# The last layer norm of a two-layer decoder, moved from a loop of its own into the last pass over the experts

### What is the reference?

```python
def _layernorm(x, axis=-1, eps=1e-05):
    m = jnp.mean(x, axis=axis, keepdims=True)
    v = jnp.var(x, axis=axis, keepdims=True)
    return (x - m) / jnp.sqrt(v + eps)

def _L1_ffn_ref(...):
    ...                       # topk_idx, topk_w: eight experts of each token, their weights
    g = jnp.einsum('th,eih->eti', x, expert_gate)
    u = jnp.einsum('th,eih->eti', x, expert_up)
    outs = jnp.einsum('eti,ehi->eth', jax.nn.silu(g) * u, expert_down)
    ...
    final = (gathered * topk_w[:, :, None]).sum(1)
    shared = _mlp(residuals, shared_gate, shared_up, shared_down)
    return final.reshape(orig_shape) + shared
...
x = _layernorm(x + _L1_ffn_ref(x, ...), axis=-1)
```

### Which lines change?

The statistics of a group are taken directly from `acc` behind the group's last additions, in the second half of the last pass. The group is normalised in place in `acc`, one step later, and SyncE stores it from there. GpSimd's power for a group stands between its subtractions of the same pass. The loops of VectorE and GpSimd behind the last pass, the copy to `rr`, the output buffer `y` and the wait for earlier stores are dropped.

```diff
@@ sp_phase4
-            with sp.Fori(0, NG) as g:
+            for g in range(NG):
                 sp.wait_ge(*four_ln["out"](g, 1))
-                sp.dma_start(rows(out, g, TILES), y[:, :, :]).then_inc(stored4.sem, 16)
+                sp.dma_start(rows(out, g, TILES), acc[:, g * TILES:(g + 1) * TILES, :]).then_inc(stored4.sem, 16)
             sp.wait_ge(*stored4(NG - 1, 16))
@@ dve_phase4, body
+                def norm_group(g):
+                    group = acc[:, g * TILES:(g + 1) * TILES, :]
+                    dve.wait_ge(*four_ln["rstd"](g, 1))
+                    dve_normalise(dve, group, group).then_inc(four_ln["out"].sem, 1)
+
+                def settle(g):
+                    if g >= 1:
+                        norm_group(g - 1)
+                    dve.wait_ge(*four["added"](it, NG + g + 1))
+                    dve_stats(dve, acc[:, g * TILES:(g + 1) * TILES, :], four_ln["var"])
+
+                if final:
+                    restart(dve, dve_chain)
                 for n in range(STEPS):
                     if first and n + 2 < NG:
                         group_low(n + 2)
                     hidden(n)
                     if n >= BEHIND or not first:
                         add(n - BEHIND)
+                    if final and n - BEHIND >= NG:
+                        settle(n - BEHIND - NG)
                 if final:
                     for n in range(STEPS - BEHIND, STEPS):
                         add(n)
+                        settle(n - NG)
+                    norm_group(NG - 1)
@@ dve_phase4
             expert_loop(dve, body)
-            dve.wait_ge(*four["added"](ITERATIONS - 1, STEPS))
-            with dve.Fori(0, NG) as g:
-                restart(dve, dve_chain)
-                link(dve, dve_chain, dve.tensor_copy(rr[:, :, :], acc[:, bass.ds(g * TILES, TILES), :]))
-                dve_stats(dve, rr, four_ln["var"])
-                dve.wait_ge(*four_ln["rstd"](g, 1))
-                dve.wait_ge(*stored4(g, 0))
-                dve_normalise(dve, y, rr).then_inc(four_ln["out"].sem, 1)
-                dve.wait_ge(*four_ln["out"](g, 1))
@@ pool_phase4, body
                     if want and not (final and want[0]):
                         expert_low(it + want[0], want[1])
+                    if final and n - BEHIND >= NG:
+                        pool_rstd(pool, n - BEHIND - NG, four_ln["var"], four_ln["rstd"])
+                if final:
+                    for g in range(NG - BEHIND, NG):
+                        pool_rstd(pool, g, four_ln["var"], four_ln["rstd"])
@@ pool_phase4
-            with pool.Fori(0, NG) as g:
-                pool_rstd(pool, g, four_ln["var"], four_ln["rstd"])
```

### Where does the old version spend its time?

The page is one execution under the profiler, slowest core; times in us unless marked ns, Lnnn a source line. Parts: engine busy times, 40 slices in busy tenths (PEclk is TensorE's granted clock), DMA queues, the critical chain, the costliest instruction groups (busy, mean ns, idle before and its releaser), DMA issues.

```text
span 4532.5 us, 65649 instructions
## 1 busy us (share of the span) xinstructions
PE 3762.8 (83%) x23808; PEld 2978.4 (66%) x23808; DVE 2369.1 (52%) x5180; ACT 1389.3 (31%) x2643; POOL 723.0 (16%) x598
## 2 busy tenths in 40 slices
PE   5777777776789988998998777768759999999995
PEld 3555555554566666676676565555558888888884
DVE  4554455453365555556555334544455555555556
ACT  1333332232234333333432222222223333333331
POOL 0000000000111111111111000000023333333332
PEclk8888888887889998998998877766679999999997
DMA  3112212203665766676575110111030000000001
GB/s 96 29 27 46 46 37 46 46 22 121 136 179 131 155 188 162 145 186 176 134 161 160 57 43 29 48 34 34 10 107 11 10 14 10 14 10 10 14 7 38
DMA packets 155526, 332.32 MB, mean 73 GB/s; under 512 B 21290, under 2 KB 67370, under 8 KB 147250
## 3 DMA queue, kind: packets, MB, share of 16 engines
q1 hardware_dynamic: 155442, 331.19, 28.1%
HBM read 259.28 MB, written 71.86 MB: 73 GB/s over the span
## 4 chain that ended last, share of the span: by engine, by line
issue 49%; PE 38%; DVE 5%; POOL 5%; ACT 2%; DMA 1%; SPq 1%; POOLq 0%; DVEq 0%; ACTq 0%
PE PS L2170 16%; PE PS L2181 8%; PE PS L1530 2%; PE PS L1653 1%; PE PS L1633 1%; POOL rstd L455 1%; PE PS L1628 1%; PE PS L419 1%; POOL k_low L1316 1%; POOL xb L1333 1%; PE PS L1535 1%; POOL xb L1325 1%; POOL q_low L1316 1%; PE PS L1136 1%; PE PS L1512 1%
## 5 line engine op out<-in xcount | busy, mean ns | idle before, releaser
L386 DVE TENSOR_REDUCE neg_max<-PS 128x4 f32<-128x1024 f32 (+1 forms) x384 | 431.8, 1131 | 264.8 <-PE PS L210 261.9
L359 ACT ACTIVATE prob<-PS 128x512 f32<-128x512 f32 (+1 forms) x768 | 389.9, 560 | 351.5 <-PE PS L238 350.9
L2252 DVE SCALAR_TENSOR_TENSOR acc<-PS,route,acc 128x256 f32<-128x256 f32 x1088 | 451.2, 477 | 52.5 <-PE PS L2181 47.5
L2293 POOL TENSOR_TENSOR h_low<-hidden_t,h_high 128x512 fp32r<-128x512 f32 x272 | 352.4, 1296 | 737.0 <-ACT h_high L2218 737.0
L455 POOL TENSOR_TENSOR rstd<-var_eps,minus_half 128x2 f32<-128x2 f32 (+1 forms) x128 | 95.8, 748 | 2340.8 <-DVE var_eps L442 2340.8
L2170 PE MATMUL PS<-x_high,w_high 128*128 128x512 f32 x1088 | 427.5, 393 | 28.0 <-DVEq L2271 28.0
L2170 PE MATMUL PS<-x_low,w_high 128*128 128x512 f32 x1088 | 427.0, 393 | 0.0
L2170 PE MATMUL PS<-x_high,w_low 128*128 128x512 f32 x1088 | 423.7, 389 | 0.0
L2243 DVE TENSOR_TENSOR hidden_t<-silu_g,PS 128x512 f32<-128x512 f32 x272 | 187.2, 688 | 434.3 <-ACT silu_g L2216 434.3
L2216 ACT ACTIVATE silu_g<-PS 128x512 f32<-128x512 f32 x272 | 162.8, 599 | 552.8 <-PE PS L2170 552.8
L2181 PE MATMUL PS<-w_high,h_low 128*128 128x256 f32 x1088 | 307.9, 283 | 0.0
(11 more groups left out here) (329 smaller groups left out, 6961.6 us busy)
## 6 DMA issues: line engine op xcount, KB each, us to landing
w_down<-in_f_down SPq DMA_DIRECT2D x32, 1408.0 KB, 9.7
w_up<-in_f_up SPq DMA_DIRECT2D x32, 1028.0 KB, 10.3
w_qkv<-in_f_qkv SPq DMA_DIRECT2D x32, 898.0 KB, 12.0
stacked_k<-scratch_k_high SPq DMA_DIRECT2D x96, 256.0 KB, 14.6
w_out<-in_f_out SPq DMA_DIRECT2D x32, 640.0 KB, 14.5
stacked_q<-scratch_q_high SPq DMA_DIRECT2D x64, 256.0 KB, 8.0
w_expert<-in_experts SPq DMA_DIRECT2D x34, 384.0 KB, 3.0
stacked_k<-scratch_k_low SPq DMA_DIRECT2D x48, 256.0 KB, 20.5
```

Source lines behind the costliest of these rows:

```text
L359: act.activation(prob[:, n % PROBS, :, 0:win], src, ACT.Exp, scale=scale).then_inc(a["exp"].sem, 1)
L386: dve.tensor_reduce(neg_max[:, h:h + 2, :].rearrange("p h q -> p (h q)"), src, AX.X, ALU.max, negate=True).then_inc(a["max"].sem, 1)
L2252: last = dve.scalar_tensor_tensor(out=acc[:, tile, :], in0=PS[:, 4 + 2 * (n % 2) + t // 2, (t % 2) * DIM:(t % 2 + 1) * DIM], scalar=route4 ...
L2293: pool.tensor_tensor(h_low[:, n % SLOTS, :], hidden_t[:, n % 2, :], h_high[:, n % SLOTS, :].bitcast(F32), ALU.subtract).then_inc(four["low ...
```

### How long did it take before?

| | |
|---|---|
| Median of 3 runs | 4551.62 us (4542.18 to 4554.33) |
| Profiled execution, its time | 4534.67 us |
| Profiled execution, its span | 4532.5 us |
| TensorE matmul busy | 3762.8 us (83%) |
| VectorE busy | 2369.1 us (52%) |
| ScalarE busy | 1389.3 us (31%) |
| GpSimd busy | 723.0 us (16%) |
| Mean granted TensorE clock | 0.869 |

### What was predicted before the run?

TensorE paced the last passes, then VectorE from the last pass's eleventh step. Late product, three groups, last power, normalisation and store ended at about 4507 us against 4532.5, 25.5 less; forecast 4526 us, range 4511 to 4541.

### Did it help?

Faster: a run takes 0.62% less time than it did.

| | before | after |
|---|---|---|
| Median | 4551.62 us (4542.18 to 4556.42, 5 runs) | 4520.49 us (4513.74 to 4525.83, 5 runs) |
| Ratio, 95% interval | | 0.9938 (0.9923 to 0.9954) |
| Profiled execution, its time | 4534.67 us | 4513.74 us |
| Profiled execution, its span | 4532.5 us | 4511.8 us |
| VectorE busy | 2369.1 us | 2363.7 us |

The kernel became faster by 31.1 us in the medians; the ratio, which is not the quotient of the two medians, makes it 28 us, and its interval 21 to 35 us. The two profiled executions differ by 20.7 us, and that number has to be taken apart before it is used, since parts of the kernel that the change doesn't touch took different times in them. A landmark does it: ScalarE splits each expert's weights (`w_high`), for the first time at the start of the last stage and for the last time in step 4 of the last pass, ahead of everything that the change moves.

What follows compares the result with a forecast made beforehand.

Steps and rivals of the forecast that it cites:

- the loop stands alone on the path, and that copy and waits go with it: Behind the last additions: only the eight-turn normalising loop fills 51.1 us; loop, copy and all power waits but the last go.
- the store of the one output buffer is no limit: Normalising loop behind the last pass: the prediction named no wait for the output buffer's store among what the change removes.
- the work does not fit in VectorE's slack: Last pass: statistics 2.03 us and normalisation 1.38 us exceed 1.72 us of slack; VectorE sets the pace from the eleventh step.
- the prediction's sum: From the added step times to the span's end: about 4507 us against 4532.5, 25.5 us less.
- VectorE's full step in the pass: Last pass: product 0.81, additions 1.66, normalisation 1.38, statistics 2.03, some 0.3 between; 6.15 us, 1.97 more than before.
- The first group's statistics: Last pass, first group: its statistics exceed VectorE's slack by 0.5 us.
- the last hidden product: End of the last pass, four full steps after the first group's statistics: starts 8.4 us late, at 4483.6 us.
- The three groups behind the last product: Behind the last hidden product: three groups of additions, normalisation and statistics at 5.35 us each.
- The last wait, normalisation and store: End of the kernel: power with its waits 1.2 us, last normalisation 1.4 us, last store 3.8 us as before.
- idle some 2 us in each step: TensorE in the last pass: idles some 2 us per step once VectorE sets the pace; its clock was expected to hold.
- The loss of 10 us: TensorE in the last pass: at half clock, a step of 8.4 us would give back about 10 us.
- The way to the other side: Clock falls in gaps, GpSimd's power delays low halves, repeated runs come out high: 4555 us; slower by over 0.3%: 0.03.

### Why was the prediction right, and what it missed in size?

The main cause of the measured gain of 31 us (ratio 0.9938, 0.9923 to 0.9954) is the serial tail. Behind the last additions stood eight turns of a loop at 5.94 us each, in which VectorE worked and waited alone, and the change took away about 20 us of it by its form (no copy, no loop, no waits for the power but the last) and 9.5 us by its place beside TensorE's steps. All of this is seen in one stretch, from the last split of expert weights to the end of the span: 106.2 us before, 76.3 us with the change.

The turn of the loop before, from VectorE's timeline, is 5.94 us from one normalisation to the next (the next starts at 4527.32 us, with the same wait of 1.23 us):

```profile
4521.39 1.38 DVE L447 TENSOR_SCALAR y<-rr,mv,rstd 128x256 f32<-128x256 f32 x4 [1.23 <-POOL rstd L455]
...
4523.34 0.69 DVE L2277 COPY rr<-acc 128x1024 f32 x1 [0.57 <-DVE y L447]
```

| Kernel | Stretch | Against before |
|---|---|---|
| before | 106.2 us | |
| the loop without its copy | 100.5 us | -5.7 us |
| unrolled and in place, behind the pass, power waited for in each group | 93.7 us | -12.5 us |
| the same with a working lag (two sets of statistics, declared behind all buffers; ahead of the weights 85.2 us) | 84.7 us | -21.5 us |
| old form (copy, wait, side buffer) inside the pass | 92.5 us | -13.7 us |
| the change without its lag | 84.2 us | -22.0 us |
| the change | 76.3 us | -29.9 us |

From before to the change three of these steps add up: unrolled and in place behind the pass 12.5 us, from there into the pass 9.5 us, and the lag 7.9 us. Each row is one profiled execution.

**That the loop stands alone on the path, and that copy and waits go with it.** Right. Taking out the copy alone gave 5.7 us; the wait for GpSimd's power was worth 7.9 us inside the pass (seven waits) and 9.0 us behind it (eight). The turn of the loop, 0.57 us of idle time seven times or 4.0 us in all, went as well.

**That the store of the one output buffer is no limit.** The prediction counted no wait for it, and the loop without its copy confirmed that: a turn fell by 0.73 us, to 5.21 us.

**That the work does not fit in VectorE's slack and makes it the pacing engine.** Right. The slack was 1.72 us per step, the added work over 3 us, and from the additions of the eleventh step of the last pass on VectorE runs without a wait up to the last group's power. The place in the pass is worth 9.5 us by the pair with the wait (93.7 against 84.2) and 8.4 us by the pair with the lag (84.7 against 76.3), about the five to six steps of slack. The pair with the wait is the cleaner one, since both kernels have the same instructions and the same eight waits. In the pair with the lag the change still waits 1.12 us for the last group's power, where the kernel with two sets waits for none. A third estimate is 9.7 us: the old form inside the pass gained 13.7 us, 4.0 us of it from the turn. The work is not hidden under TensorE's; it fills a slack, and the surplus lengthens the pass.

**The sizes.** The stretch gained 29.9 us where the prediction's sum said 25.5. The terms that were mis-sized:

- VectorE's full step in the pass: 6.15 us was predicted, 5.72 us measured. Some 0.3 us between instructions were added to the records' durations, but consecutive instructions overlap in the records by up to 0.1 us: additions of 1.65 us are followed by the normalisation after 1.57. The additions followed the product after 0.60 us, where the prediction took 0.81 us from a step in which VectorE had waited. The normalisation went the other way, 1.59 us up to the next instruction instead of 1.38. The first group's statistics made the next product 0.3 us late and not 0.5. So the last hidden product was 6.4 us late and not 8.4 (it started at 4490.80 us; with the old step of 4.18 us, counted on from the eleventh product at 4463.48, it would have been 4484.38).
- The three groups behind the last product: 15.3 us from that product to the end of the last statistics instead of 16.9, as a group took 4.78 to 5.05 us and not 5.35.
- The last wait, normalisation and store: 5.7 us and not 6.4. The store's part was 3.2 us instead of 3.8, for a reason that no run separated. It was 3.2 to 3.4 us in the four kernels in which SyncE issues the stores without a loop and the last two groups are some 4 us or more apart, 3.8 to 3.9 us in the two with SyncE's loop, and 3.7 to 3.8 us in the two with two sets, where the last two groups are normalised right behind each other.

Together that is 4.2 us.

The Trainium skill, "Perfetto Trace Analysis", section "DVE / Act Engine Instruction", says that the profiler's record of a VectorE instruction runs up to the acknowledgement of its writes, while the next one may already begin its reads. The overlapping records here (0.08 us between the additions and the normalisation) agree with it.

**TensorE.** The prediction had it idle some 2 us in each step and asked whether its clock would hold. It idled less, 6.7 us in two waits near the end, because its down multiplications take the hidden product of two steps before: this ready work carried it to 4485 us, though VectorE was late from 4468 us on. The granted clock stayed 1.00 (2.4 GHz) up to 4491 us and fell to 0.72 as a mean only in the last 6.2 us, where the 12 matmuls left were not on the path. The loss of 10 us that it named for a half clock did not come.

**The way to the other side**, by which TensorE's clock falls in the gaps, GpSimd's power delays the low halves and the repeated runs come out high, did not come true. The clock fell only where it cost nothing. In each step of the change GpSimd had ended the power 0.28 us before it could start the low half, so no low half was late by it. And the median came out low, at 4520.49 us against the forecast of 4526.

**What the totals can't show.** Code ahead of the last stage, the same in all eight profiled kernels, let the stage begin anywhere from 3326.3 to 3343.9 us. The two profiled executions differ by 20.7 us only because the one after came to that stage 10.2 us late.

### What carries over to other kernels?

A loop behind the main work, on an engine that has slack inside it, has two gains in it that should be priced apart: what its form wastes (copy, turns, waits for a helper engine), which can be won where it stands, and the slack in the main loop, which caps what moving it can hide. Here they were 20 to 21.5 us and 8.4 to 9.5 us, by the order in which they are taken. A lag between producer and consumer hides a wait only if other work stands between them at that place: the same lines hid 1.12 us per group inside the pass and nothing behind it. Where executions differ by more than the change is worth, measure from a landmark just ahead of it to the end.

### What did the runs show of the hardware?

**A VectorE instruction held up beside GpSimd.** In the pass a group's normalisation took 1.64 to 1.68 us, behind it 1.37 to 1.38 us. Of the four instructions only the first is long. The second group's in the change, VectorE first, and GpSimd's subtraction of that time:

```profile
4475.84 0.71 DVE L447 TENSOR_SCALAR acc<-acc,mv,rstd 128x256 f32<-128x256 f32 x1
...
4476.47 0.40 DVE L447 TENSOR_SCALAR acc<-acc,mv,rstd 128x256 f32<-128x256 f32 x1
```

```profile
4475.10 1.30 POOL L2301 TENSOR_TENSOR h_low<-hidden_t,h_high 128x512 fp32r<-128x512 f32 x1 [0.28 <-ACT h_high L2218]
```

The subtraction ends at 4476.40 us and VectorE's next instruction starts at 4476.47. In the change without its lag the subtraction had ended before the normalisation began, and that took 1.38 to 1.39 us. With the old form in the pass it was the copy that met it: 0.95 to 0.99 us instead of 0.69, and 0.78 us in the one step where the two overlapped by only 0.2 us. GpSimd itself was not slower (1.27 to 1.30 us). Overlap alone does not lengthen an instruction of VectorE: the additions that ran beside the subtraction kept 1.66 us, and so did, in the change without its lag, the statistics with 1.41 us. The Trainium skill, "SBUF — State Buffer", section "Who interferes with whom", has VectorE and GpSimd share one pair of ports under an exclusive lock; that the normalisation and the copy were long only where they met the subtraction agrees with it. The price was 0.3 us in each of five steps.

**Buffer addresses and the matmul rate.** In the kernel with the new form behind the pass and a working lag, two sets of small buffers, declared ahead of the expert weights, moved the weights' addresses. The gate and up multiplications went from means of 389 to 392 ns to 394 to 396 ns, the step of the stage from 4.18 to 4.22 us and the stage from 1100.0 to 1110.5 us. Declared behind all buffers they cost none of that in the steady steps. The down multiplications kept their 281 to 283 ns in both, and earlier stages' multiplications were as long in that execution as in the others (382 and 379 ns for the two largest groups), so a slower chip does not explain it. Each of the two is one profiled execution, though, and the totals do not show the difference (11.9 and 12.4 us under the kernel before). Which property of the addresses does it was not tried.
